# Patch convolution, two attention layers and experts on eight cores: the order of the first loads, who rounds the weights, and ten products ahead of the convolution

**Profiler page.** The page is one execution under the profiler, slowest core; times in us unless marked ns, Lnnn a source line. Parts: engine busy times, 40 slices in busy tenths (PEclk is TensorE's granted clock), DMA queues, the critical chain, the costliest instruction groups (busy, mean ns, idle before and its releaser), DMA issues.

```text
span 541.0 us, 9530 instructions; the slowest of 8 cores (533.6 to 541.0 us)
## 1 busy us (share of the span) xinstructions
PE 465.4 (86%) x3030; PEld 318.5 (59%) x3030; DVE 324.7 (60%) x699; ACT 277.1 (51%) x677; POOL 139.7 (26%) x265
## 2 busy tenths in 40 slices
PE   0896999999999799999899998999888678792993
PEld 0896999998745344454444544444444238681983
DVE  3837708267689388676595774977773014571462
ACT  4001010101366766878777787676766474751451
POOL 3030120201424312235111342222123212344343
PEclk9998999999999999999999999999999696886897
DMA  6964401033000133400335002359200510015210
GB/s 185 279 178 131 132 1 46 17 73 69 9 2 2 24 70 70 122 1 15 69 71 130 2 1 51 73 110 180 71 1 20 127 30 6 19 33 138 48 33 24
DMA packets 22883, 36.01 MB, mean 67 GB/s; under 512 B 6092, under 2 KB 17260, under 8 KB 22738
## 3 DMA queue, kind: packets, MB, share of 16 engines
q1 hardware_dynamic: 21426, 32.31, 25.4%
q0 software_dynamic: 1408, 3.09, 2.0%
HBM read 23.45 MB, written 6.30 MB: 55 GB/s over the span
## 4 chain that ended last, share of the span: by engine, by line
PE 49%; issue 19%; DVE 11%; ACT 7%; DMA 6%; SPq 4%; POOL 4%; DVEq 0%; POOLq 0%; ACTq 0%
PE ring L576 21%; PE O L576 17%; PE CV L576 10%; DVE rm L1084 5%; ACT P L899 4%; SPq L556 3%; DMA raw<-x 2%; DMA big<-w_conv 2%; DMA tile_rows<-sorted_rows 1%; POOL sorted_rows L1404 1%; ACT stack_second L891 1%; POOL rmp L1324 1%; DVE x_parts L1027 1%; DVE x_parts L1025 1%; POOL rm L1328 1%
## 5 line engine op out<-in xcount | busy, mean ns | idle before, releaser
L1084 DVE TENSOR_REDUCE rm<-ring 120x1 f32<-120x360 f32 x384 | 184.5, 525 | 69.2 <-PE ring L576 65.3
L899 ACT ACTIVATE P<-ring 120x360 f32<-120x360 f32 x384 | 153.2, 476 | 55.4 <-PE ring L576 48.7
L576 PE MATMUL ring<-stack_second 96*120 96x360 bf16 (+1 forms) x384 | 99.0, 336 | 7.9 <-ACT P L899 5.2
L576 PE MATMUL ring<-big 96*120 96x360 bf16 (+1 forms) x384 | 98.9, 327 | 3.2 <-ACT P L899 2.0
L576 PEld LDWEIGHTS ring<-stack_second 96*120 96x120 bf16 (+1 forms) x384 | 48.0, 134 | 58.6 <-issue 29.5
L576 PEld LDWEIGHTS ring<-big 96*120 96x120 bf16 (+1 forms) x384 | 48.6, 133 | 41.9 <-issue 22.0
L576 PE MATMUL CV<-x_parts,wch 128*128 128x360 f32 x196 | 54.1, 353 | 15.3 <-DVE wcl L1036 15.3
L576 PE MATMUL O<-x_parts,wch 128*128 128x360 f32 x196 | 61.5, 376 | 4.1 <-DVE x_parts L1027 4.1
L1324 POOL CAST rmp<-rm 120x6 bf16<-120x6 f32 x96 | 20.2, 210 | 146.6 <-DVE rm L1093 107.3
L576 PEld LDWEIGHTS CV<-x_parts,wch 128*128 128x128 f32 x196 | 37.1, 197 | 15.7 <-issue 15.3
L928 ACT ACTIVATE P<-ring,b 128x120 f32<-128x120 f32 x104 | 28.8, 364 | 27.6 <-PE ring L576 27.5
(11 more groups left out here) (145 smaller groups left out, 535.7 us busy)
## 6 DMA issues: line engine op xcount, KB each, us to landing
raw<-x SPq DMA_DIRECT2D x8, 594.0 KB, 4.0
big<-parts SPq DMA_DIRECT2D x96, 45.0 KB, 2.1
stack_second<-parts SPq DMA_DIRECT2D x96, 45.0 KB, 2.1
w<-c_w SPq DMA_DIRECT2D x16, 256.0 KB, 5.5
sorted_rows<-c_empty SPq DMA_DIRECT2D x2, 1572.2 KB, 20.7
tile_rows<-sorted_rows SPq DMA_DIRECT2D x4, 483.8 KB, 7.8
raw<-x SPq DMA_DIRECT2D x3, 540.0 KB, 3.6
big<-w_conv SPq DMA_DIRECT2D x2, 640.0 KB, 8.7
```

Source lines behind the costliest of these rows:

```text
L576: return nc.tensor.matmul(out_ap, lhsT, rhs, start=start, stop=stop, skip_group_check=True, **kw)
L899: nc.scalar.activation(P[n % NP][:, j % 2, :], half(use)[0:KB, :], ACT.Exp, scale=SCALE).then_inc(read[slot(use)], 1)
L1084: nc.vector.tensor_reduce(rm[u % 2][:, n // 2, n % 2:n % 2 + 1], half(use)[0:KB, :], AX.X, ALU.max).then_inc(read[slot(use)], 1)
```

**Old kernel.**

| | before |
|---|---|
| time, median of 3 (lowest to highest) | 543.07 us (542.69 to 543.62) |
| the profiled execution's own time | 542.8 us |
| span of its slowest core, core 4 (all cores) | 541.0 us (533.6 to 541.0) |
| mean granted TensorE clock, core 4 (all cores) | 0.953 (0.953 to 0.966) |
| TensorE, VectorE, ScalarE busy | 86%, 60%, 51% of the span |
| ScalarE's three high parts of the first rows end at | 8.73, 10.88 and 12.41 us |
| VectorE has both parts of the last weights at | 26.66 us |
| a convolution product before and after 19.65 us, start to start | 0.30 and 0.17 us |
| SyncE issues the first constant at | 14.37 us |

**Computes.**

```python
h = unfold(x, 7, 7, stride 3, pad 3) @ W.T + b        # x: 16 x 128 x 60 x 108 -> 16 x 720 tokens x 128
h = h + attention(layernorm(h))                        # 8 heads of 16, with rotary tables
# second block, with its own weights:
n = layernorm(h)
h2 = layernorm(n + attention(n)) * g + b
idx, gw = argmax(softmax(h2 @ gate)), max(softmax(h2 @ gate))
out = h + gw * (gelu(h2 @ W1[idx] + b1[idx]) @ W2[idx] + b2[idx])
```

**Patch.** The load of the second rows' first two chunks is issued ahead of the constants, the third behind eleven constants that the first layer needs, the third rows (image 1, first half) ahead of the other 17 constants, and the last rows behind them. The two groups of constants have counts of their own. The high parts of the weights are made by ScalarE, the low parts stay with VectorE. Ahead of the convolution TensorE makes ten products of a buffer filled with ones, into the bank of conv0.1, which nobody reads: one as soon as the buffer is filled, then three, four and two, each group behind one more high part of the first rows. They are float32 products of 128x128 by 128x360.

```diff
--- before.py
+++ after.py
@@ -86,6 +86,7 @@
 RAW_ROWS = 11
 W_CHUNKS = ((0, 4), (4, 12), (12, 20), (20, 30), (30, 40), (40, TAPS))
 BIG_TAPS = 40
+WARM = (1, 3, 4, 2)
 
 
 TERMS = ((0, 0), (0, 1), (1, 0), (1, 1), (0, 2), (2, 0))
@@ -347,6 +348,7 @@
     "ones": [C, C], "earlier": [KB, KB], "steps": [KB, E, NB], "first": [KB, E, E], "last": [1, E, E],
     "tile_no": [1, TILES, E],
 }
+FIRST_LOADS = ("vecs", "mean_w", "q0", "qp0", "k0", "kp0", "v0", "cos", "sin", "bv0", "ident")
 LATE_EXPERTS = (range(0, 3), range(3, 6), range(6, E))
 LATE = {"w1": [C, E, FF], "w2": [C, E * FB, C]}
 WHOLE = {"ids": [KB, B, NB], "empty": [B, TILES * SLOTS, ROW]}
@@ -467,6 +469,12 @@
         bigf = big[:, :].bitcast(F32)
         w_raw = [bigf[:, 0:BIG_TAPS * C], qk[:, :, :].rearrange("p a b -> p (a b)")[:, 0:(TAPS - BIG_TAPS) * C]]
 
+        def raw_weights(c):
+
+            t0, t1 = W_CHUNKS[c]
+            src, at = (w_raw[0], t0) if t0 < BIG_TAPS else (w_raw[1], t0 - BIG_TAPS)
+            return src[:, at * C:(at + t1 - t0) * C].rearrange("p (t n) -> p t n", n=C)
+
         def part_of(n, hf):
 
             return parts[:, n:n + 4:3, cols(hf)]
@@ -477,9 +485,11 @@
 
         w_in = [sem(f"w_in{c}") for c in range(len(W_CHUNKS))]
         w_high, w_split = sem("w_high"), sem("w_split")
-        consts_loaded, late_loaded, cleared = sem("consts_loaded"), sem("late_loaded"), sem("cleared")
+        first_loaded, rest_loaded = sem("first_loaded"), sem("rest_loaded")
+        late_loaded, cleared = sem("late_loaded"), sem("cleared")
         raw_in = [sem(f"raw_in{n}") for n in range(len(raw_buffers))]
         x_high, x_split = sem("x_high"), sem("x_split")
+        warm_ready = sem("warm_ready")
         full = {s: sem(f"{s}_full") for s in BANKS}
         read = {s: sem(f"{s}_read") for s in BANKS}
         sq_ready, log_ready, rstd_ready, n_ready = sem("sq_ready"), sem("log_ready"), sem("rstd_ready"), sem("n_ready")
@@ -499,7 +509,8 @@
         stored = [sem(f"stored{n}") for n in range(Y_ROWS)]
         held = {nc.vector.engine: sem("held_vector"), nc.gpsimd.engine: sem("held_gpsimd")}
 
-        ALL_CONSTS = 16 * len(LOADS)
+        FIRST_LOADED = 16 * len(FIRST_LOADS)
+        REST_LOADED = 16 * (len(LOADS) - len(FIRST_LOADS))
         X_CLEARED = 3 * 2 * 2
         CLEARED = X_CLEARED + 2
         LATE_LOADED = 16 * 2 * E
@@ -552,11 +563,18 @@
                 if c == 2:
                     sp.wait_ge(w_in[0], 16)
                 load_weights(c)
+            load_rows(0, 1, 0)
+            load_rows(0, 1, 1)
+            for name in FIRST_LOADS:
+                sp.dma_start(K[name][:], consts[name]).then_inc(first_loaded, 16)
+            load_rows(0, 1, 2)
+            for c in range(CH):
+                load_rows(1, 0, c)
             for name in LOADS:
-                sp.dma_start(K[name][:], consts[name]).then_inc(consts_loaded, 16)
-            for m, hf in ((0, 1), (1, 0), (1, 1)):
-                for c in range(CH):
-                    load_rows(m, hf, c)
+                if name not in FIRST_LOADS:
+                    sp.dma_start(K[name][:], consts[name]).then_inc(rest_loaded, 16)
+            for c in range(CH):
+                load_rows(1, 1, c)
             stack_heads(sp, 0, 0)
             for u in range(0, UNITS - 2, 2):
                 stack_heads(sp, *unit_stacked(u))
@@ -770,11 +788,21 @@
                     last = mm(dst, hid[n % 2][:, f, :], w2_tile[n % 2][:, f, :], start=(f == 0), stop=(f == FB - 1))
                 last.then_inc(full[slot(use)], 1)
 
+            def warm_up():
+
+                pe.wait_ge(warm_ready, 1)
+                for chunk, count in enumerate(WARM):
+                    if chunk:
+                        pe.wait_ge(x_high, chunk)
+                    for _ in range(count):
+                        mm(half("conv0.1"), sq[:, 0:C], sq[:, 0:HL])
+
+            warm_up()
             pe.wait_ge(cleared, CLEARED)
             for t in range(2 * B * TAPS):
                 conv_tap(t // (2 * TAPS), t // TAPS % 2, t % TAPS)
                 if t == CONSTS_AT:
-                    pe.wait_ge(consts_loaded, ALL_CONSTS)
+                    pe.wait_ge(first_loaded, FIRST_LOADED)
                 for step, hf in first_chain(t):
                     if step == "mean":
                         mean(0, 0, hf)
@@ -811,6 +839,7 @@
                     elif step == "move":
                         move(i, n)
 
+            pe.wait_ge(rest_loaded, REST_LOADED)
             for u in range(UNITS):
                 for s in range(STEPS):
                     ahead, more = next_max(u, s)
@@ -936,8 +965,11 @@
                 act.wait_ge(raw_in[buffer], 16 * fillings)
                 src, hi, _ = raw_and_parts(0, 0, c)
                 nc.scalar.activation(hi, src, ACT.Copy).then_inc(x_high, 1)
+            for c, (t0, t1) in enumerate(W_CHUNKS):
+                act.wait_ge(w_in[c], 16)
+                nc.scalar.activation(wch[:, t0:t1, :], raw_weights(c), ACT.Copy).then_inc(w_high, 1)
             act.wait_ge(cleared, CLEARED)
-            act.wait_ge(consts_loaded, ALL_CONSTS)
+            act.wait_ge(first_loaded, FIRST_LOADED)
             nc.scalar.activation(minus[:], K["ident"][0:KB, 0:KB], ACT.Copy, scale=-1.0).then_inc(minus_ready, 1)
             for hf in range(2):
                 evac_conv(0, hf)
@@ -979,6 +1011,7 @@
                     elif step == "load":
                         load(i, n)
 
+            act.wait_ge(rest_loaded, REST_LOADED)
             for u in range(UNITS):
                 for s in range(STEPS):
                     of, heads = heads_in(u, s)
@@ -1028,10 +1061,7 @@
 
             def split_weights(c):
                 t0, t1 = W_CHUNKS[c]
-                src, at = (w_raw[0], t0) if t0 < BIG_TAPS else (w_raw[1], t0 - BIG_TAPS)
-                src = src[:, at * C:(at + t1 - t0) * C].rearrange("p (t n) -> p t n", n=C)
-                dve.wait_ge(w_in[c], 16)
-                nc.vector.tensor_copy(wch[:, t0:t1, :], src).then_inc(w_high, 1)
+                src = raw_weights(c)
                 dve.wait_ge(w_high, c + 1)
                 nc.vector.tensor_tensor(wcl[:, t0:t1, :], src, wch[:, t0:t1, :].bitcast(F32), ALU.subtract).then_inc(w_split, 1)
 
@@ -1221,15 +1251,16 @@
                 nc.vector.scalar_tensor_tensor(out_rows[:], out_rows[:], row[:, WEIGHT:WEIGHT + 1], row[:, C:2 * C],
                                                ALU.mult, ALU.add).then_inc(read[slot(use)], 1)
 
+            nc.vector.memset(sq[:, 0:HL], 1.0).then_inc(warm_ready, 1)
             dve.wait_ge(cleared, X_CLEARED)
             for c in range(CH):
                 split_rows(0, 0, c)
             for c in range(len(W_CHUNKS)):
                 split_weights(c)
             dve.wait_ge(cleared, CLEARED)
-            dve.wait_ge(consts_loaded, ALL_CONSTS)
             for c in range(CH):
                 split_rows(0, 1, c)
+            dve.wait_ge(first_loaded, FIRST_LOADED)
             centre(0, 0, 0)
             for c in range(CH):
                 split_rows(1, 0, c)
@@ -1265,6 +1296,7 @@
                     elif step == "assign":
                         assign_tiles(i)
 
+            dve.wait_ge(rest_loaded, REST_LOADED)
             for u in range(UNITS):
                 for s in range(STEPS):
                     ahead, more = next_max(u, s)
```

**Effect.** Run time went down by 1.2%.

The changed kernel takes 536.85 us (median of 4, 535.84 to 537.99) against 543.23 us for the kernel before on the same chip (median of 4): the ratio is 0.9878, 95% interval 0.9858 to 0.9899, or 6.4 us less.

What follows compares the result with a forecast made beforehand. The prediction took TensorE to set the end. On core 4 its terms, 4.15 + 1.4 + 1.3 - 0.4, gave 6.5 us, taken as the kernel's gain; it forecast 536.4 us, range 533.8 to 539.6.

Steps and rivals of the forecast that it cites:

- The gap of 4.15 us on core 4: After the first image half TensorE stands 4.15 us until VectorE has split the second rows; all of it would go.
- the half clock behind it: After the gap TensorE's granted clock is 0.50 (1.2 GHz) for a while; the some 1.4 us lost there would go.
- The mean would wait about 0.4 us for ScalarE's read: Behind the first half, the mean now waits for ScalarE's read of that half, which costs some 0.4 us.
- 1.3 us net at the start: First convolution products: TensorE held until about 16.2 us, then 14 or so at 0.17 instead of 0.30 us; 1.3 us gained.
- The sum for core 4: Whole gain summed for core 4: 4.15 + 1.4 + 1.3 - 0.4 = 6.5 us.
- The cores would draw together near 532 to 535 us: Ends of all cores: little spread left, near 532 to 535 us, so the slowest core's gain is the kernel's.
- The strongest way to a slower kernel: At the start, unread products at half clock hold the first real product past 20 us; about 544 us; slower overall 0.03.

**Why the prediction was right.**

The main cause: TensorE no longer waits for the second rows of the first image. They used to be issued behind 28 constants, at 28.0 to 30.7 us, and TensorE stood 1.8 to 6.0 us for them after the first half, and on five of the eight cores began the second half at the half clock, 1.2 GHz. With only the order of the loads changed the kernel took 538.75 us against 544.37 before on the same chip, a ratio of 0.9887 (0.9857 to 0.9916), where the whole change gives 0.9878. With only the unread products added it took 1.0018 of the time before, that is no less.

The prediction gave 536.4 us, and 536.85 was measured. Point by point:

- **The gap of 4.15 us on core 4 and the half clock behind it would go: right.** The trace after the change has the two halves 0.18 us apart, like any two products, at a granted clock of 1.00. From the second half's first product to the end of the convolution the changed kernel takes 96.05 us; core 4 took 97.16 before, and the cores whose clock had not fallen took 95.75. So the half clock cost core 4 1.4 us, as estimated.
- **The mean would wait about 0.4 us for ScalarE's read: right in kind, 0.3 us in size** (96.05 less 95.75). The gap used to hide this wait.
- **The unread products and ScalarE's high parts together would give 1.3 us net at the start, with the first product at about 16.2 us: right in mechanism and size, but the working does not give the number.** By the prediction's own numbers 14 products at 0.17 instead of 0.30 us save 1.8 us and a start at 16.2 instead of 15.32 costs 0.9, which leaves 0.9 and not 1.3. It also let eight unread products wait until 10.9 us, where the change makes only six of the ten wait for the second high part. Measured against the kernel with the new order alone, the first product comes 0.65 us later in the mean (15.53 for 14.88) and the first half takes 2.11 us less (25.95 for 28.06): 1.45 us net. From the second real product on they come 0.17 us apart on all eight cores.
- **What each of the two gives by itself is less plain.** The changed kernel without the unread products has its first product 1.15 us earlier and takes 1.9 us more for the first half, so they give 0.74 us net at the end of the convolution; in the time, that kernel (0.9867, 0.9838 to 0.9897) is not told apart from the one with them. With the high parts given back to VectorE the changed kernel took 537.43 us, 0.9866, and its convolution ends no later; without the unread products ScalarE's casts bring the first product forward by 0.4 us. The two parts pull at the same moment, and the later of them decides.
- **The sum for core 4: right.** It ended the convolution at 144.36 us before and at 137.06 after, 7.3 us earlier, where 6.5 had been summed up. But the last high part of its first rows was ready 0.66 us earlier in that execution (11.75 instead of 12.41 us); counted from there, the gain is 6.6 us.
- **The cores would draw together near 532 to 535 us, and the gain of the slowest core would be that of the kernel: this step failed, and that the time came within 0.5 us is in part luck.** At the end of the convolution the cores did draw together: 6.0 us apart before (140.09 to 146.11), 3.4 us after (136.08 to 139.46). At the end of the span they are 8.0 us apart, 528.2 to 536.2, and 5.6 to 7.2 us in three other executions of the changed kernel, against 7.4 us before. Against the profiled execution before (537.2 us), the mean of the cores is 4.4 to 5.7 us lower in the four executions after (531.5 to 532.8), less than the 6.4 us of the kernel's time. The rest of the kernel takes 392.1 to 399.8 us by core, and the slowest core of the profiled execution (core 6) ended the convolution almost first, at 136.37 us. Two things that it lost later can be read: the loads of the sorted rows came later than on core 1, and in the eight microseconds from 446 to 454 its granted clock was 0.64, on core 7 in the same stretch 1.00, as the rows below show. Since the other kernels measured here scatter as much (the rest takes 391.5 to 399.1 us in them), this is scatter by core and execution and not shown to come from the change.

TensorE's wait for the sorted rows in the changed kernel's timeline (start us, us, engine line op, count, idle before and releaser), core 6 and then core 1:

```profile
423.66 0.66 PE L761 MATMUL CV<-ident,tile_rows 120*128 120x120 f32 x2 [3.77 <-DMA tile_rows<-sorted_rows]
```
```profile
420.29 0.66 PE L761 MATMUL CV<-ident,tile_rows 120*128 120x120 f32 x2 [1.10 <-DMA tile_rows<-sorted_rows]
```

Busy time by stretch of the same kernel, core 6 and then core 7 (the tenth number is the granted clock, ahead of the DMA share and the GB/s):

```profile
446.00:454.00 8.00, 7.11 (x36) 6.66 (x37) 2.98 (x8) 2.95 (x12) 1.03 (x1) 0.64 0.03 10
```
```profile
446.00:454.00 8.00, 7.17 (x53) 6.33 (x54) 4.45 (x13) 4.01 (x16) 2.15 (x2) 1.00 0.06 17
```

TensorE is busy for as long on both, and 36 products are recorded on one and 53 on the other.

The strongest way to a slower kernel, the unread products holding the first real product past 20 us, did not come: the latest core started at 17.45 us. An unread product does take 1.2 us at the half rate, as was feared, but on the four cores read the rate doubled between 11.4 and 15.6 us, and each of the rest took 0.6 us.

On the queue: what set the time of the second rows was when SyncE came to issue them. Before the change VectorE took up their first chunk 5.1 to 6.6 us after it was issued. With two loads put ahead of 28 constants and the third left behind them, VectorE took up the first as soon as the weights were split, at 24.2 to 27.1 us, and the third at 37.1 to 41.4, that is 4.0 to 6.5 us after its issue. The Trainium skill, "DMA: Bandwidth & Descriptors", section "Queues, rings and completion order", says that each DMA engine takes the descriptors of a ring in order, while completion is not in order for the queue as a whole. The rows agree with the first; that loads land out of order no run here shows.

On the clock: on core 4 the convolution's products of 360 columns came 0.30 us apart at the start of the kernel before and 0.17 us apart from 19.65 us on. The Trainium skill, "TensorE: Matmul & The Clock Gate", section "Back-to-back issue gap", gives for the gap of a single product the columns divided by 1.2 for the cold engine, 300 ns by its formula, which the trace shows, and the columns divided by 2.4 plus 2.5 ns for the warm one, 152.5 ns, which the trace does not show: it is 0.17 us. The section itself says that in a stream of weight loads and products both set the distance, and these products have a weight load each. The sums here go by the trace.

**What to carry to other kernels.**

Issue loads in the order in which their data is wanted, and look in the queue for a transfer that stands behind others that are wanted later; here two loads put ahead of the constants, and nothing else, brought the time from 542.66 to 538.88 us on one chip (0.9927). Before warming an engine up ahead of its first stage, look for the wait that comes next: if that wait ends at a time of its own, as it did here for the second rows, the faster stage makes the wait longer and gains nothing: the products alone gave a ratio of 1.0018. Read the gain at the end of the changed stage on all cores and not only in the total time, since later scatter of some microseconds by core hides terms of one microsecond.

**What the runs showed of the hardware that had not been expected.**

- The granted clock reads 1.00 from 15 to 19 us of the kernel before, while the products there come at the half rate (0.30 us apart). The same is seen for the unread products of the changed kernel, below for core 7: three records in a microsecond at first and five later, with a column of 1.00 in both. At the start of a span the rate of products of one shape is the better sign; after the gap the column was right (0.50).

Records of the unread products alone, core 7 of the changed kernel (us, PE busy with count, PEclk, DMA share, GB/s):

```profile
12.00:13.00 1.00, 1.00 (x3) 1.00 0.59 143
...
16.00:17.00 1.00, 1.00 (x5) 1.00 1.16 264
```

- The half clock came on the cores whose TensorE had stood 3.5 to 6.0 us between the two halves in the kernel before (five cores), and on all eight in the kernel with the unread products alone (4.8 to 9.25 us; on the core that stood 9.25 us it lasted to about 55 us). It did not come on the five that had stood 1.7 to 2.3 us, three in the kernel before and two in the one with two loads ahead of the constants. After these short stops the engine lost the stop alone: from there to the end of the convolution it took 95.75 us on each of them.
- The issue of one constant from the queue is not of fixed length: mostly 0.4 to 0.7 us, but 2.48 us for one on core 6 of the changed kernel, at a DMA share of 1.00, and 3.28 us for one on core 5. With two loads ahead of the constants, four of the 28 took 1.5 to 1.9 us on core 4 and all of them 19.7 us, where they had taken 16.1 before; so the third chunk left at 35.83 us.
- The last nine of the ten float32 products took 7.5 to 8.8 us on the eight cores of the changed kernel, at a rate that doubled on the way, and the first real product behind them moved with the arrival of the first rows and with the moment of that doubling, from 14.04 to 17.45 us.
